# A two-layer hypergraph network on one Trainium2 core: GpSimd's additions, the order of the opening, and the last z transposes

## The edit

It has four parts. **GpSimd:** W1's subtraction waits until batch 1's x statistics are done (`x_step` at 22). The eight x additions of batch 1 move ahead of W2's subtraction, and wait for four drained tiles of C in place of the first two z low parts. Batch 2's h0 additions (which wait for ScalarE's h0 of batch 2) move ahead of the sixteen b2 additions. **ScalarE:** PT's banks 2 and 3 are drained ahead of the two W2 passes, and these stand between the relus of z's tiles 0, 1 and 2; the z splits and edge means of the last part go in pairs. **VectorE:** the first half of batch 1's edge inverse stands right behind the upper inverse root, and the bias and degree factors move behind the first two edge tiles; low parts of z and of edge means go in pairs as on ScalarE. **SyncE:** the last incidence transpose of batch 1 goes ahead of all z transposes of batch 0; in the step in which only z is transposed (batch 6 is stored, batch 7 transposed) all four transposes stand ahead of the four stores.

```diff
--- before.py
+++ after.py
@@ -319,10 +319,17 @@
                     if turn_h and q == QUARTERS - 1:
 
                         sp.wait_ge(inc_ready, b.count(QUARTERS, 3 * QUARTERS) * QT)
+                    if turn_z and not turn_h:
+                        transpose_z(b.next(1), q)
+                        continue
                     sp.wait_ge(out_ready, b.count(QUARTERS, q + 1) * QT)
                     store(b, q)
                     if turn_z:
                         transpose_z(b.next(1), q)
+                if turn_z and not turn_h:
+                    for q in range(QUARTERS):
+                        sp.wait_ge(out_ready, b.count(QUARTERS, q + 1) * QT)
+                        store(b, q)
                 if turn_h:
                     for q in range(QUARTERS):
                         transpose_inc(b.next(2), q)
@@ -357,12 +364,9 @@
             for q in range(QUARTERS - 1):
                 sp.wait_ge(inc_ready, T + QT * (q + 1))
                 transpose_inc(nxt, q)
-            for q in range(2):
-                sp.wait_ge(zs_ready, QT * (q + 1))
-                transpose_z(b0, q)
             sp.wait_ge(inc_ready, 2 * T)
             transpose_inc(nxt, QUARTERS - 1)
-            for q in range(2, QUARTERS):
+            for q in range(QUARTERS):
                 sp.wait_ge(zs_ready, QT * (q + 1))
                 transpose_z(b0, q)
             load_x(Batch(0, 2))
@@ -401,19 +405,22 @@
             pool.wait_ge(max_here, 1)
             nc.gpsimd.partition_all_reduce(wall[:, 0:2], wm[:, 0:2], P, RMAX).then_inc(max_all, 1)
             pool.wait_ge(w_hi, 1)
+            pool.wait_ge(x_step, 2 * X_STEPS)
             nc.gpsimd.tensor_tensor(w1s[:, :, LO, :], w1f, w1s[:, :, HI, :], ALU.subtract).then_inc(w_ready, 1)
+            pool.wait_ge(c_drained, T // 2)
+            for t in range(T):
+                nc.gpsimd.tensor_tensor(res[:, 1, t, :], x_in[:, t, :], res[:, 1, t, :], ALU.add).then_inc(x_added, 1)
             pool.wait_ge(w_hi, 2)
             nc.gpsimd.tensor_tensor(w2s[:, :, LO, :], gf, w2s[:, :, HI, :], ALU.subtract).then_inc(w_ready, 1)
-            pool.wait_ge(zs_ready, 2)
-            for t in range(T):
-                nc.gpsimd.tensor_tensor(res[:, 1, t, :], x_in[:, t, :], res[:, 1, t, :], ALU.add).then_inc(x_added, 1)
             pool.wait_ge(x_added, 2 * T)
+            add_h0(Batch(0, 2))
             pool.wait_ge(b2_loaded, 16)
             for slot in range(2):
                 for t in range(T):
                     nc.gpsimd.tensor_tensor(res[:, slot, t, :], res[:, slot, t, :], b2_row[:, :],
                                             ALU.add).then_inc(res_ready, 1)
-            for n in range(N - 2):
+            add_b2(Batch(0, 2))
+            for n in range(1, N - 2):
                 add_h0(Batch(0, n + 2))
                 add_b2(Batch(0, n + 2))
 
@@ -764,12 +771,14 @@
             for g in range(GROUPS):
                 h0_tiles(b1_, g)
                 h0_hi_part(b1_, g)
+            drain_b(b0, 2)
+            drain_b(b0, 3)
+            z_relu_tile(b0, 0)
             act.wait_ge(w2_scale, 5)
             copy(w2s[:, :, HI, :], gf, scale=wr[:, 3:4])
+            z_relu_tile(b0, 1)
             copy(gf, gf, scale=wr[:, 3:4]).then_inc(w_hi, 1)
-            drain_b(b0, 2)
-            drain_b(b0, 3)
-            for t in range(T // 2 + 1):
+            for t in range(2, T // 2 + 1):
                 z_relu_tile(b0, t)
             act.wait_ge(z_half, 4)
             nc.scalar.activation(z_ln[:, 1, 0:T // 2], z_ln[:, 0, 0:T // 2], ACT.Sqrt).then_inc(z_half, 1)
@@ -782,11 +791,15 @@
             z_split(b0, 2)
             z_split(b0, 3)
             t1_hi_part(b1_, 0)
-            for t in range(T // 2, T):
-                z_split(b0, t)
-                t1_hi_part(b1_, t - T // 2 + 1)
-            for t in range(T // 2 + 1, T):
-                t1_hi_part(b1_, t)
+            t1_hi_part(b1_, 1)
+            z_split(b0, 4)
+            z_split(b0, 5)
+            t1_hi_part(b1_, 2)
+            t1_hi_part(b1_, 3)
+            z_split(b0, 6)
+            z_split(b0, 7)
+            for et in range(T // 2, T):
+                t1_hi_part(b1_, et)
             for n in range(N - 2):
                 phase_d(Batch(0, n))
                 phase_b(Batch(0, n + 1), Batch(0, n + 2))
@@ -1137,22 +1150,24 @@
             z_lo(b0, 0)
             z_lo(b0, 1)
             inverse_root(z_ln, z_step, b0, Z_STEPS, ZN_SCALE, upper)
+            edge_inverse(nxt, 0)
+            z_lo(b0, 2)
+            z_lo(b0, 3)
+            t1_lo_part(nxt, 0)
+            t1_lo_part(nxt, 1)
             dve.wait_ge(w2_scale, 5)
             dve.wait_ge(bias_read, 1)
             V.tensor_scalar(bw_row[:, :], bw_row[:, :], wr[:, 1:2], ZN_SCALE * W_SCALE * XW_SCALE,
                             ALU.mult, ALU.mult).then_inc(bias_step, 1)
             second_degree_factor(b0)
-            z_lo(b0, 2)
-            z_lo(b0, 3)
-            edge_inverse(nxt, 0)
-            t1_lo_part(nxt, 0)
-            for t in range(T // 2, T):
-                et = t - T // 2 + 1
-                z_lo(b0, t)
-                if et == T // 2:
-                    edge_inverse(nxt, 1)
-                t1_lo_part(nxt, et)
-            for et in range(T // 2 + 1, T):
+            z_lo(b0, 4)
+            z_lo(b0, 5)
+            t1_lo_part(nxt, 2)
+            t1_lo_part(nxt, 3)
+            edge_inverse(nxt, 1)
+            z_lo(b0, 6)
+            z_lo(b0, 7)
+            for et in range(T // 2, T):
                 t1_lo_part(nxt, et)
             for n in range(N - 2):
                 phase_d(Batch(0, n), Batch(0, n + 1))
```

## The computation

```python
def hypergraph_conv(x, adj, W, b):
    H = (adj != 0).astype(x.dtype)
    w = adj.reshape(N, -1)[:, :C]
    xw = jnp.einsum('ncd,hd->nch', x, W)
    Dn = 1 / jnp.einsum('nce,ne->nc', H, w)      # 0 where the sum is 0
    Be = 1 / H.sum(axis=1)                       # 0 where the sum is 0
    m = Be[:, :, None] * jnp.einsum('nce,nch->neh', H, xw)
    return Dn[:, :, None] * jnp.einsum('nce,neh->nch', H, m) + b

h = jnp.maximum(layernorm(x), 0.0)
z = jax.nn.relu(hypergraph_conv(h, adj, W1, b1))
z = layer_norm(z, gamma, beta)
out = x + h + hypergraph_conv(z, adj, W2, b2)
```

## Baseline

| | |
|---|---|
| median of three runs | 646.03 us (645.78 to 646.50) |
| the profiled execution: its own time | 646.54 us |
| its span in the trace | 644.8 us |
| TensorE busy | 621.7 us (96%) |
| VectorE | 477.5 us (74%) |
| ScalarE | 290.6 us (45%) |
| GpSimd | 107.0 us (17%) |
| mean granted clock of TensorE | 0.997 |
| chain that ended last: PE, DVE, ACT, DMA | 87%, 7%, 3%, 2% |

### Profiler output for the unedited kernel

One profiled execution on the slowest core, in us unless ns is written; L12 is line 12 of the kernel. 1 busy time (PEld: TensorE's weight loads), 2 busy tenths in 40 slices (PEclk: granted clock), 3 DMA queues, 4 the chain that ended last, 5 costly groups with the idle time before them and its releaser, 6 DMA issues.

```text
span 644.8 us, 11996 instructions
## 1 busy us (share of the span) xinstructions
PE 621.7 (96%) x4808; PEld 468.0 (73%) x4808; DVE 477.5 (74%) x1148; ACT 290.6 (45%) x540; POOL 107.0 (17%) x132
## 2 busy tenths in 40 slices
PE   2999799999999999999999999999999999999898
PEld 2756557688586885778766886768858688577787
DVE  6889887984688765996679947798478876288532
ACT  4374636364344634455263632646334363125520
POOL 0111834012120302103040040401212021000000
PEclk9999899999999999999999999999999999999999
DMA  8993591039901598107951099313990069000701
GB/s 336 250 340 79 107 335 48 34 75 217 346 19 33 147 176 332 34 1 174 243 238 34 12 221 279 144 34 83 204 363 7 33 144 183 1 1 5 193 1 66
DMA packets 146215, 89.78 MB, mean 139 GB/s; under 512 B 134896, under 2 KB 135536, under 8 KB 141168
## 3 DMA queue, kind: packets, MB, share of 16 engines
q1 hardware_dynamic: 146160, 89.02, 51.1%
HBM read 47.06 MB, written 8.39 MB: 86 GB/s over the span
## 4 chain that ended last, share of the span: by engine, by line
PE 87%; DVE 7%; ACT 3%; DMA 2%; issue 0%; SPq 0%
PE acc L575 17%; PE acc L592 17%; PE acc L515 15%; PE acc L536 11%; PE acc L556 11%; PE acc L495 7%; PE acc L497 7%; PE acc L436 1%; PE acc L438 1%; DMA z<-z_split_ring 1%; DVE z L924 1%; DVE stat L929 1%; DVE z_split_ring L945 1%; DMA x_in<-x 1%; DVE edge_means L1011 1%; DVE incidence L860 1%
## 5 line engine op out<-in xcount | busy, mean ns | idle before, releaser
L575 PE MATMUL acc<-xw_split,incidence 128*128 128x256 f16 x1024 | 113.2, 273 | 0.0
L592 PE MATMUL acc<-edge_means,incidence_t 128*128 128x256 f16 x1024 | 113.1, 273 | 0.0
L622 ACT ACTIVATE edge_means<-acc,edge_inverse 128x256 f16<-128x256 f32 x128 | 55.5, 474 | 121.3 <-PE acc L575 65.9
L575 PEld LDWEIGHTS acc<-xw_split,incidence 128*128 128x128 bf16 x1024 | 100.1, 98 | 13.2 <-DVE xw_split L960 0.2
L592 PEld LDWEIGHTS acc<-edge_means,incidence_t 128*128 128x128 bf16 x1024 | 100.2, 98 | 13.1
L495 PE MATMUL acc<-h_split,incidence 128*128 128x257 f16 x448 | 98.6, 273 | 0.0
L497 PE MATMUL acc<-h_split,incidence 128*128 128x256 f16 x448 | 98.6, 273 | 0.0
L515 PE MATMUL acc<-incidence_t,edge_means 128*128 128x512 bf16 x448 | 97.8, 379 | 0.0
L556 PE MATMUL acc<-w_split,z 128*128 128x256 f16 x768 | 87.4, 275 | 8.1 <-DVE edge_means L1011 6.3
L556 PEld LDWEIGHTS acc<-w_split,z 128*128 128x128 f16 x768 | 75.5, 99 | 18.9 <-issue 7.4
L536 PE MATMUL acc<-w_split,pt_split 128*128 128x512 f16 x384 | 84.2, 379 | 0.0
(11 more groups left out here) (104 smaller groups left out, 636.7 us busy)
## 6 DMA issues: line engine op xcount, KB each, us to landing
adj_in<-adj SPq DMA_DIRECT2D x32, 1024.0 KB, 10.1
out<-residual SPq DMA_DIRECT2D x32, 256.0 KB, 2.4
x_in<-x SPq DMA_DIRECT2D x7, 1024.0 KB, 5.5
edge_weights<-adj SPq DMA_DIRECT2D x7, 512.0 KB, 3.7
x_in<-x SPq DMA_DIRECT2D x2, 512.0 KB, 4.5
z<-w1t SPq DMA_DIRECT2D x1, 512.0 KB, 12.9
xw_split<-w2t SPq DMA_DIRECT2D x1, 512.0 KB, 13.6
incidence_t<-incidence SPq DMA_TRANSPOSE x32, 5.0
```

Source lines behind the costliest of these rows:

```text
L575: last = nc.tensor.matmul(acc[:, 0:DOUT], inc[:, b.slot, ct, P * et:P * (et + 1)], xw[:, ct, part, :], start=(ct == 0 and part == HI), sto ...
L592: last = nc.tensor.matmul(acc[:, 0:DOUT], inc_t[:, b.slot, ct, et, :], edge[:, et, part, :], start=(et == 0 and part == HI), stop=(et == T ...
L622: return nc.scalar.activation(o, i, ACT.Copy, **kw)
```

## Forecast, written ahead of the run

TensorE was taken as the bound, with at most 10.5 us at stake in its waits at both ends. 646.54 less 5.0 (opening) and 2.1 (end) gave 639.4, less 0.5 to the median 638.9 us; range 636.0 to 641.0.

## Measured

The edit saved 0.79% of the run time.

The changed kernel takes **640.06 us**, the median of four runs from 639.93 to 640.76, beside 645.90 for the kernel before (four runs): a ratio of 0.9921, 95% interval [0.9908, 0.9934]. The forecast was 638.9 with a range of 636.0 to 641.0: the time lies inside the range, but 1.2 us above the forecast and 0.3 above the band of 638.1 to 639.8 that had most of the chance. The profiled execution took 639.93 us with a span of 638.1; before it was 646.54 and 644.8. Lines of code stand up to 13 further down: L825 is the old L812, L909 the old L896, L937 the old L924, L1020 the old L1007; in the experiments they differ by a few more.

What follows compares the result with a forecast made beforehand.

Steps and rivals of the forecast that it cites:

- rival 2: Batch 0's stage E: VectorE's ten instructions each lose a whole GpSimd addition; 640 to 643 us, chance 0.12.
- rival 4: Last batch's end: the transpose is bound by its own transfer, only 0.6 us gained; 640.4 us, chance 0.06.
- The opening: Work up to the end of batch 0's stage D: D ends at 84.05 in place of 89.06, gain 5.0 us.
- The hold: Lower variance: VectorE's two-input instructions wait for GpSimd's running instruction; a 2.4 us lead becomes 0.6 us late.
- rival 1: VectorE is not held in the lower variance; the opening gives 7.9 us, kernel 636.0 us, chance 0.15.
- landing time: Batch 0's z transposes before stage D: issue to landing taken as 3.65 us, from a range of 3.6 to 4.3.
- four waits under 1.3: Batch 0's stage D: TensorE waits ahead of tiles 0, 2, 4 and 6, 3.2 us in all in place of 8.3.
- The bound 4.3: Upper end of the 3.6 to 4.3 us that a z transpose was said to take from issue to landing.
- The end: Last batch's stage D: stores behind the last z transposes, gain 2.1 us, lower bound 0.6.
- Stage E: Batch 0's stage E: b2 additions beside VectorE's degree instructions cost it 2.3 us, priced at nothing, range 0 to 4.1.
- cover of 2.8: Slack before batch 2's stage A needs VectorE's incidences: 2.3 us, and 0.5 more as VectorE leaves D sooner.
- rival 3: Batch 0's stage D: short waits leave TensorE at 1.2 GHz, D ends at 92.4, kernel slower; chance 0.03.

Runs made afterwards that it cites:

- W2-first kernel: Changed kernel with GpSimd's W2 subtraction ahead of the x additions, four of these behind z's fourth split: 637.21 us, ratio 0.9862.
- two stores-between kernels: Changed kernel with each batch 6 store again ahead of a batch 7 z transpose: 641.14 us; the same plus 160 semaphore increments at TensorE's head: 653.99 us.
- the 160 increments: 160 increments of an unused semaphore at TensorE's head, on the changed kernel with stores again between the last z transposes: 653.99 us, ratio 1.0115.

## Looking back

### Why the prediction was right, and where it was off

**What bounds, and how much is at stake**: right. The whole difference lies in batch 0's and the last batch's D. The time alone would not say so: 640.06 lies in the band of rival 2 (640 to 643) and near rival 4 (640.4), and only the traces below put both out.

**The opening**: each step came within 0.4 us: statistics 0.17 (0.16 forecast); PT drained at 45.23 (45.5), VectorE on it at 45.86 (46.1); tile 3 drained at 52.06, its end 52.8 (53.0); additions at 52.89; lower variance 57.07 to 61.18 (57.26 to 61.2); first split 63.53 (63.6); edge inverse 68.69 (69.0). The hold was the step that could most easily have been left out: a sum without it would have given 636.0, rival 1. The W2-first kernel makes rival 1's condition true, and shows what it is worth: 637.21, as D still loses 2.06 us to the third transpose.

**The mis-sized term** is the landing time. D had three waits, not "four waits under 1.3": 1.32, 0.64 and 1.58 us. The prediction took 3.65 us for the transposes "as nothing else loads the queue"; the third took 5.31, as its last share came 1.54 us behind the others, with a code block of TensorE's at 77.0. With 3.65 tile 4 would not have waited, tile 6 would have waited 1.1 for the fourth transpose, and D would have ended at 81.1 + 2.8 = 83.9, near the 84.05 of the forecast. It ended at 84.52: 0.6 us. The bound 4.3 came from the four landings of the opening, and "3.6 to 4.3 elsewhere" is a wrong reading: six more of that trace's 32 z transposes took 4.6 to 5.7 us, in stages where TensorE waits for none. The row at 604.87 with 5.81 was known, and was put down to the store.

**The end**: the size was right (2.1), the reason only in part. Without the stores the last transpose goes out 1.0 us earlier (3.1 us after D's first matmul, 4.1 before), which is worth about 0.5; the other 1.6 are that it lands at 603.21, just ahead of a code block at 603.4, where before a block at 608.5 met it. That the block missed it is luck: nothing in the prediction reckoned with it. Rival 4 had the stores' share right, but took the rest for lasting. The two stores-between kernels show the two parts.

**Stage E** beside the b2 additions: right. The degree instructions took 1.44 and five times 1.34 in place of 1.21, the small ones up to 0.77:

```profile
102.26 1.44 DVE L882 SCALAR_TENSOR_TENSOR junk<-incidence,edge_weights 128x1024 f32<-128x1024 bf16 x1
...
104.02 1.34 DVE L882 SCALAR_TENSOR_TENSOR junk<-incidence,edge_weights 128x1024 f32<-128x1024 bf16 x1
...
113.91 0.77 DVE L903 TENSOR_SCALAR dn_conv<-dn_tmp,weight_factor 128x8 f32<-128x8 f32 x1
```

That is 2.2 us (2.3 forecast) within a cover of 2.8, and stage A of batch 2 has no wait. The holds did come back there, but a degree instruction lost 0.13 to 0.23 us and not a whole addition of 0.69. GpSimd lost too: its sixteen additions took 17.28 us in place of 13.11. Rival 2 is out, and so is rival 3, the clock at 1.2 GHz: it stayed at 1.00 through D.

**Two slips** in the rivals' sums bear on nothing: half of rival 2 gives 639.6 (each hold halved) or 640.9 (the 4.1 us halved), not 640.5; and rival 3 is 1.2 us slower by stage D alone, so it passes 0.2% with next to none of stage B at the low clock, not from a tenth on. **Not tested** by any kernel here: the earlier place of the last incidence transpose, priced at nothing.

**From the profile to the median**: the prediction took 0.5 us off, since the profiled execution of before was that much above its median. For the changed kernel it was 0.13 below. So the sum for the profiled execution, 639.4, missed by 0.5, and the median by 1.2: 0.5 of it is the landing, 0.6 this step. Executions of one kernel differ by up to 3 us here (643.80 to 646.95 for before), and by 7 with the stores between (639.90 to 646.92). Where a code block meets a transpose would give steps of 0.5 to 2 us, and the end of batch 0's stage A stands at 27.25 to 28.46 us in the eleven traces without the 160 increments; but the runs without a profile show neither, so this stays open.

### What to carry to other kernels

A small VectorE instruction with two SBUF inputs took here as long as the GpSimd instruction beside it (0.65 to 0.76 us under additions of 0.69, 2.16 under one of 2.13, in place of 0.16). Drains from PSUM lost nothing and degree instructions of 1.21 us lost 0.13 to 0.23. So long GpSimd work goes beside those, and not over a chain of small dependent instructions: the place of sixteen additions was worth 5.3 us. Undo edits both singly and in groups, since they don't add up: those additions undone alone cost 5.3 us, undone with GpSimd's other two edits about 1.7. And before a late transfer is put down to its neighbours in the queue, look at when its single shares land.

### What the runs showed of the hardware that was not expected

A 16 KB block of TensorE's code takes one DMA engine for about 1 us (0.96 for the one at 77.0). That the blocks are TensorE's is concluded from their moving with the instructions put at its head. The table of DMA traffic for 76.9 to 78.0 us of the changed kernel has it:

```profile
q8 instruction: 1, 0.02, 5.5%
```

With a block in flight a DMA transpose could land some 1.5 us late, by one share or as a whole, depending on when the block came (the counts stand below the table of shares). There is one block for each 127 matmuls on average (4808 / 38), and 64 instructions ahead of the first matmul moved the one in the opening by 3.0 us (77.0 to 74.0) and the one in the last D by 6.4 (603.4 to 597.0). Nothing in the kernel's text says where they fall. Also, 64 semaphore increments at TensorE's head left its first matmul in place (11.59 us), while 160 put it off by 13.8 us. The traces say why: the increments start at 0.65 us and take 0.15 us each from start to start, so 64 are through at 10.4, while TensorE still waits for its data, and 160 only at about 25.
